# Four engines of one transformer-stack kernel: one merged order of work replaced by an order of its own for each engine

**Profiler page.** The page is one execution under the profiler, slowest core; times in us unless marked ns, Lnnn a source line. Parts: engine busy times, 40 slices in busy tenths (PEclk is TensorE's granted clock), DMA queues, the critical chain, the costliest instruction groups (busy, mean ns, idle before and its releaser), DMA issues.

```text
span 2006.2 us, 37215 instructions
## 1 busy us (share of the span) xinstructions
PE 1770.8 (88%) x14150; PEld 1172.4 (58%) x14150; DVE 1316.3 (66%) x3605; ACT 1109.4 (55%) x3866; POOL 234.6 (12%) x264
## 2 busy tenths in 40 slices
PE   7887988899888998889988998889888998887789
PEld 3555566555665565655656565555665566555456
DVE  5454768667685767767786767766686677757520
ACT  4463845558363855648364764747455583726233
POOL 1001011010211012020110102020110102111100
PEclk9999999999999999999999999999999999999999
DMA  6000000000000000000000000000000000000001
GB/s 197 12 1 18 1 1 1 1 18 1 1 1 6 13 2 1 2 18 1 1 1 1 18 1 1 1 18 1 1 1 1 6 2 1 1 1 1 1 12 33
DMA packets 25718, 20.21 MB, mean 10 GB/s; under 512 B 2307, under 2 KB 23110, under 8 KB 25542
## 3 DMA queue, kind: packets, MB, share of 16 engines
q1 hardware_dynamic: 25320, 17.75, 3.1%
q10 hardware_dynamic: 222, 0.09, 0.0%
HBM read 15.73 MB, written 2.10 MB: 9 GB/s over the span
## 4 chain that ended last, share of the span: by engine, by line
PE 53%; DVE 22%; ACT 19%; issue 4%; POOL 1%; DMA 0%; ACTq 0%; POOLq 0%; DVEq 0%
PE ps L909 14%; PE ps L917 10%; ACT probs L1583 9%; PE ps L968 5%; ACT s_probs L1583 4%; PE ps L1084 4%; DVE neg_max L1850 4%; PE ps L905 3%; PE ps L978 2%; DVE stats L1857 2%; DVE tok L1870 2%; DVE probs L1892 2%; PE ps L1108 2%; PE ps L1059 2%; PE ps L960 1%
## 5 line engine op out<-in xcount | busy, mean ns | idle before, releaser
L1583 ACT ACTIVATE probs<-ps,neg_max 128x128 f32<-128x128 f32 x1024 | 360.4, 387 | 192.0 <-DVE neg_max L1850 191.5
L1583 ACT ACTIVATION_READ_ACCUMULATOR probs<-ps,neg_max 128x1 f32 x1024 | 232.2, 227 | 0.0
L1583 ACT ACTIVATE s_probs<-ps,s_max 128x128 f32<-128x128 f32 x672 | 183.6, 401 | 83.4 <-DVE s_max L1850 83.4
L1850 DVE TENSOR_REDUCE neg_max<-ps 128x4 f32<-128x512 f32 x256 | 164.5, 684 | 91.7 <-PE ps L968 91.6
L720 POOL TENSOR_TENSOR rstd<-var_eps,minus_half 128x4 f32<-128x4 f32 x88 | 90.9, 1033 | 1007.5 <-DVE var_eps L1863 1007.5
L1577 ACT ACTIVATE probsT<-ps 128x512 f32<-128x512 f32 (+1 forms) x270 | 166.3, 641 | 37.0 <-PE ps L978 33.2
L1892 DVE TENSOR_TENSOR probs<-probs,inv 128x512 f32<-128x512 f32 x256 | 178.9, 699 | 8.8
L1857 DVE BATCH_NORM_STATS2 stats<-ps 128x6 f32<-128x128 f32 x352 | 78.0, 284 | 144.4 <-PE ps L917 142.8
L978 PE MATMUL ps<-ident,probs 128*128 128x128 f32 x1024 | 160.1, 281 | 13.3 <-DVE probs L1892 8.4
L978 PEld LDWEIGHTS ps<-ident,probs 128*128 128x128 f32 x1024 | 114.8, 141 | 76.0 <-issue 33.1
L1850 DVE TENSOR_REDUCE s_max<-ps 128x4 f32<-128x512 f32 x168 | 108.1, 685 | 72.9 <-PE ps L1084 72.9
(11 more groups left out here) (302 smaller groups left out, 3436.6 us busy)
## 6 DMA issues: line engine op xcount, KB each, us to landing
x_in<-in_x SPq DMA_DIRECT2D x8, 256.0 KB, 3.0
c_in<-in_ctx SPq DMA_DIRECT2D x8, 256.0 KB, 3.5
skip_in<-in_mask_BxS_ik SPq DMA_DIRECT2D x8, 256.0 KB, 3.7
out<-headsT SPq DMA_DIRECT2D x28, 64.0 KB, 1.8
w_qkv_sa<-in_L_xattn_sa_wv SPq DMA_DIRECT2D x2, 256.0 KB, 5.5
bv_all_sa<-in_L_xattn_sa_bv SPq DMA_DIRECT2D x2, 256.0 KB, 5.9
w_qkv_ca<-in_L_xattn_ca_wq SPq DMA_DIRECT2D x1, 512.0 KB, 3.5
w_qkv_ca<-in_L_xattn_ca_wk SPq DMA_DIRECT2D x1, 512.0 KB, 4.4
```

Of the source, the lines that this page charges most:

```text
L1583: last = A(dst[:, u % dst.shape[1], h * 128:h * 128 + 128], bank(st, (tag, "s", u))[:, h * 128:h * 128 + 128], ACT.Exp, bias=src_max[:, u ...
L1850: V.tensor_reduce(dst[:, u % 2, :], bank(st, (tag, "s", u)).rearrange("p (h k) -> p h k", h=4), AX.X, ALU.max, negate=True).then_inc(max_r ...
```

**Old kernel.**

| | us |
|---|---|
| median of three runs | 2012.43 |
| lowest, highest | 2004.27, 2020.36 |
| profiled execution, span | 2006.2 |
| TensorE (PE) busy | 1770.8 (88%) |
| VectorE (DVE) busy | 1316.3 (66%) |
| ScalarE (ACT) busy | 1109.4 (55%) |
| GpSimd (POOL) busy | 234.6 (12%) |

**Task.**

```python
# L0: E 128, 16 heads of 64
x  = layer_norm(mha(x, x, x, sa..., trg_mask, causal=True) + x)      # "sa", ln1
x  = layer_norm(mha(x, ctx, ctx, ca..., src_mask) + x)               # "ca", ln2
x  = layer_norm(relu(x @ ffn_w1 + b1) @ ffn_w2 + b2 + x)             # ln3
# L1: softmax attention, 16 heads of 8, relu on q, k, v, row mask
x  = attention(relu(x Wq), relu(ctx Wk), relu(ctx Wv)) + x           # "l1"
# L2: linear attention, 8 heads of 16, elu + 1 on q and k
c  = encoder_layer(ctx + ctx)                                        # "en", "enf"
x  = decoder_layer(x, c)                                             # "d0", "d1", "d1f"
# L3: layer norms, softmax attention, 8 heads of 16, then a scan over the tokens
x  = x + mha(layer_norm(x), layer_norm(ctx))                         # "b3", "x3", "l3"
U  = (layer_norm(x) @ W_in.T + b_in) @ Bmat                          # "z3"
s  = silu(s @ A.T) + u_t   for each token;   x + s @ Cmat + mod
```

**Patch.** MAIN_ORDER becomes four lists, one for PE, ACT, DVE and POOL. Each holds the steps of its engine alone, in an order of its own. The exponentials of ScalarE (e) and the maxima of VectorE (m) get steps of their own, one for each head, where before both heads of a pair went with s. The side stream is cut finer (places: 86 for all before; 90 on PE, 64 on ACT, 100 on DVE, 13 on POOL after), and each engine has its own places for it; steps that only marked time are gone. PSUM banks follow from the order on PE. The evicting engine comes from a named set, ON_VECTOR, in place of a rule by parity; the names in the set (odd k and o, all v, f1 and f3) are those that the rule gave to VectorE. No computation is added or dropped; the one new wait of PE is for the loaded weights at a first y.

```diff
-MAIN_ORDER = ("as0 i1 ax0 aq1 ak1 av10 ax1 ak2 at0 as1 av00 av11 aq2 at1 ax2 av01 at2 av02 av03 as2 ak3 ax3 "
-              "av12 ao0 at3 ax4 ax5 ak4 aq3 aq4 as3 ak5 ao1 at4 ax6 at5 ax7 as4 av13 ak6 at6 ao2 ax8 aq5 at7 "
...
+ORDER = {
+    "PE": ("as0 aq1 i1 ak1 av10 ak2 as1 at0 av00 av11 av01 aq2 at1 av02 av03 at2 as2 at3 ak3 ao0 av12 ak4 aq3 "
+            "aq4 as3 ak5 ao1 at5 at4 as4 at6 av13 ak6 ao2 aq5 at8 at7 as5 ak7 aq6 aq7 ao3 at9 as6 ao4 cv00 at11 "
...
+    "ACT": ("aq1 i1 ae0 ae1 ak2 at0 ae2 aq2 at1 ae3 at2 at3 ae4 ae5 ak4 aq3 ao0 aq4 ae6 ae7 at5 at4 at6 ae8 ak6 "
...
+    "DVE": ("am0 am1 ak1 av10 ax0 ax1 am2 av00 av11 av01 am3 ax2 av02 av03 ax3 am4 am5 ak3 av12 ax4 ax5 am6 am7 "
...
+    "POOL": ("y1 n1 y2 n2 y3 i0+").split(),
+}
-SIDE_AT = (3, 4, 8, 8, 11, 14, 16, 18, 21, 24, 24, 28, 29, 32, 33, 35, 36, 38, 42, 43, 44, 46, 46, 52, 53, 53,
...
+SIDE_AT = {
+    "PE": (3, 6, 8, 13, 15, 15, 17, 17, 19, 19, 22, 22, 22, 23, 23, 25, 26, 27, 27, 30, 31, 31, 33, 33, 35, 36,
...
+    "ACT": (3, 4, 6, 7, 10, 10, 11, 13, 13, 13, 13, 16, 16, 18, 20, 20, 21, 23, 26, 26, 28, 31, 31, 31, 32, 35,
...
+    "DVE": (2, 2, 5, 7, 12, 13, 13, 15, 17, 17, 19, 19, 19, 19, 23, 24, 24, 29, 30, 30, 31, 31, 33, 33, 35, 36,
...
+    "POOL": (0, 0, 0, 1, 1, 1, 1, 1, 1, 1, 2, 2, 4),
+}
-        if kind in ("v", "y", "n"):
-            by = "D"
-        elif kind in ("k", "o") or tag in ("ffn", "in"):
-            by = "A" if tag == "in" else "AD"[item[-1] % 2]
-        else:
-            by = "A"
-        order.append((item, bank, by))
+            order.append((item, bank, "D" if kind in ("y", "n") or name in ON_VECTOR else "A"))
...
-            interleave(main(Pass(0)), setup, SETUP_AT)
+            interleave(main(Pass(0)), setup, SETUP_AT[engine])
             for g in range(1, GROUPS):
-                interleave(main(Pass(g)), side(Pass(g - 1)))
+                interleave(main(Pass(g)), side(Pass(g - 1)), SIDE_AT[engine])
...
                 for j in range(PAIRS[tag]):
                     scores(j)
+                    yield
                     if j:
                         outputs(j - 1)
-                    yield
-                    yield
+                        yield
                     for n in range(2):
                         wait_emptied(pe, i, SIDE, (tag, "s", 2 * j + n))
                         for h in range(4):
                             last = nc.tensor.transpose(bank(SIDE, (tag, "t", 2 * j + n))[:, h * 128:h * 128 + 128],
                                                        s_probs[:, n, h * 128:h * 128 + 128], ident[:, :])
                         last.then_inc(filled[SIDE], 1)
+                        yield
                     if j and 2 * j % per == 0:
                         heads_back(i, SIDE, tag, 2 * j // per - 1)
-                    yield
+                        yield
...
                 for j in range(PAIRS[tag]):
                     for n in range(2):
                         exps(i, SIDE, tag, before, 2 * j + n, s_max, s_probs)
-                    yield
+                        yield
...
                     take(i, SIDE, (tag, "t", 2 * j), s_probsT[:, 0, :], ACT.Copy)
                     yield
```

More of the change, by code:

```diff
@@ L68, in main_items @@
             return [(tag, "s", 2 * int(n)), (tag, "s", 2 * int(n) + 1)]
+        if kind in "em":
+            return [(tag, "s", int(n))]
         if kind == "v":
@@ L76, in main_items, with from_the_start @@
     return [("ln" + name[1:], {"y": "y", "r": "norm", "n": "n"}[kind])]
[L79 to L82, removed]
+STEPS = {engine: [main_items(name) for name in names] for engine, names in ORDER.items()}
+NEXT_GROUP = {item for name in ORDER["PE"] if name.endswith("+") for item in main_items(name)} | {("masks", "make")}
+def from_the_start(engine):
+    return sorted((item for step in STEPS[engine] for item in step), key=lambda item: item not in NEXT_GROUP)
+ON_VECTOR = set(
+    ("ak1 av10 av00 av11 av01 av02 av03 ak3 av12 ak5 ao1 av13 ak7 ao3 cv00 ao5 ao7 cv01 cv10 ck1 cv11 cv02 cv03 "
+     "cv12 ck3 cv13 co1 ck5 co3 ck7 co5 co7 f1 f3")
+.split())
 class Pass:
@@ L93 @@
 NO_FILL = ("scale", "norm", "make")
-IDLE = 1
 BUSY = {"ln2": 16}
 PAIRS = {tag: per * G // 2 for tag, (per, _) in SMALL.items()}
-SIDE_AT = (3, 4, 8, 8, 11, 14, 16, 18, 21, 24, 24, 28, 29, 32, 33, 35, 36, 38, 42, 43, 44, 46, 46, 52, 53, 53,
[3 rows of a table removed]
-SIDE_STEPS = len(SIDE_AT)
+SIDE_AT = {
[4 rows of a table added]
+    "ACT": (3, 4, 6, 7, 10, 10, 11, 13, 13, 13, 13, 16, 16, 18, 20, 20, 21, 23, 26, 26, 28, 31, 31, 31, 32, 35,
+            35, 36, 39, 43, 43, 43, 48, 48, 48, 50, 50, 50, 53, 57, 57, 57, 62, 69, 69, 82, 83, 85, 85, 88, 92,
+            92, 93, 93, 95, 95, 95, 95, 95, 95, 95, 95, 95, 96, 98),
+    "DVE": (2, 2, 5, 7, 12, 13, 13, 15, 17, 17, 19, 19, 19, 19, 23, 24, 24, 29, 30, 30, 31, 31, 33, 33, 35, 36,
[4 rows of a table added]
+    "POOL": (0, 0, 0, 1, 1, 1, 1, 1, 1, 1, 2, 2, 4),
+}
 SETUP_STEPS = 9
-SETUP_AT = [n * len(MAIN_STEPS) // SETUP_STEPS for n in range(SETUP_STEPS)]
+SETUP_AT = {"PE": (1, 19, 33, 48, 58, 76, 94, 110, 115),
+            "ACT": (3, 14, 26, 40, 48, 61, 77, 93, 95),
+            "DVE": (2, 18, 29, 43, 54, 72, 82, 96, 100),
+            "POOL": (0, 0, 0, 0, 0, 4, 4, 4, 4)}
 class Stream:
@@ L135, in main_fills @@
     order, n = [], 0
[L136 to L145, removed]
-        else:
-            bank, n = (2, 4)[n % 2], n + 1
-        if kind in ("v", "y", "n"):
-            by = "D"
-        elif kind in ("k", "o") or tag in ("ffn", "in"):
-            by = "A" if tag == "in" else "AD"[item[-1] % 2]
-        else:
-            by = "A"
-        order.append((item, bank, by))
+    for name, step in zip(ORDER["PE"], STEPS["PE"]):
+        for item in step:
+            tag, kind = item[:2]
+            if kind == "s":
+                bank = item[2] % 2
+            elif kind == "o":
+                bank = 3
+            elif kind == "y":
+                bank = 0
+            elif item[:3] == ("ca", "v", 1) and item[3] < 2:
+                bank = (1, 3)[item[3]]
+            else:
+                bank, n = (2, 4)[n % 2], n + 1
+            order.append((item, bank, "D" if kind in ("y", "n") or name in ON_VECTOR else "A"))
     return order
@@ L197, in side_fills @@
     return order
[L200 to L209, removed]
 def last_fills():
@@ L282 @@
 RESIDUALS = {SIDE: ("en", "enf", "d0", "d1", "d1f"), LAST: ("d0", "d1", "d1f"), AHEAD: ("en", "enf")}
-LAST_AT = (0, 0, 1, 5, 8, 10, 15, 16, 19, 21, 23, 24, 25, 26, 27, 32, 35, 36, 39)
+LAST_AT = (1, 1, 2, 6, 9, 11, 16, 17, 20, 22, 24, 25, 26, 27, 28, 33, 36, 37, 40)
 def main_counts():
-    by = {item: by for item, _, by in main_fills()}
-    bank = {item: bank for item, bank, _ in main_fills()}
-    count, filled_at, emptied_at, before, last = {"F": 0, "A": 0, "D": 0}, {}, {}, {}, {}
+    filled_at, emptied_at, before, last = {}, {}, {}, {}
     for p in range(-1, GROUPS):
-        for step in MAIN_STEPS:
+        for step in STEPS["PE"]:
             for i, item in placed(Pass(p), step):
[L294 to L304, removed]
+                filled_at[i.g, item] = len(filled_at) + 1
+                before[i.g, item] = last.get(MAIN.bank[item])
+                last[MAIN.bank[item]] = (i.g, item)
+    for engine in ("ACT", "DVE"):
+        count = 0
+        for p in range(-1, GROUPS):
+            for step in STEPS[engine]:
+                for i, item in placed(Pass(p), step):
+                    if engine == "DVE" and item[1] in ("s", "y", "scale", "make"):
+                        continue
+                    count += 1
+                    emptied_at[i.g, (item[0], "y") if item[1] == "norm" else item] = count
     return filled_at, emptied_at, before
@@ L348 @@
 IDENT_STEPS = 2
-COLUMNS_TURNED_AT = MAIN_ORDER.index("i0+") + 1
-VECTORS_TURNED_AT = 12
+COLUMNS_TURNED_AT = ORDER["PE"].index("i0+") + 1
+VECTORS_TURNED_AT = {"PE": ORDER["PE"].index("aq2"), "DVE": ORDER["DVE"].index("ax2")}
 SETUP_VSTEPS = 19
@@ L354, with interleave @@
 FINAL_GROUPS = [(n, 4) for n in range(0, FINAL_BLOCKS - 4, 4)] + [(FINAL_BLOCKS - 4, 3), (FINAL_BLOCKS - 1, 1)]
[L357 to L361, removed]
+def interleave(main, side, at):
+    done = taken = 0
+    while True:
+        while side is not None and taken < len(at) and at[taken] <= done:
             next(side)
             taken += 1
+        if next(main, "end") == "end":
+            break
+        done += 1
     assert side is None or next(side, "end") == "end"
@@ L580, in column_source, with passes @@
             return I[c].rearrange("(c p) -> c p", p=128)
-        def passes(eng, main, side, setup, last, ahead):
+        def passes(engine, main, side, setup, last, ahead):
             alone(main(Pass(-1)))
-            interleave(main(Pass(0)), setup, SETUP_AT)
+            interleave(main(Pass(0)), setup, SETUP_AT[engine])
             for g in range(1, GROUPS):
-                interleave(main(Pass(g)), side(Pass(g - 1)))
```

(58 more changed lines are left out.)

56 lines of the change are left out of this document (18 added, 38 removed), and 24 rows, old and new, of tables (MAIN_ORDER, ORDER, SIDE_AT).

**Forecast.** The prediction took TensorE to bound the kernel, with some 184 us idle in the passes. A quarter of that, 46 us, was to go: 2012 - 46 gives 1966 us, with a range of 1915 to 2022 us.

**Effect.** New time over old: 0.9484, so faster.

| | before | after |
|---|---|---|
| median, timed side by side, us | 2013.04 | 1909.45 |
| lowest, highest, us | 2004.27, 2020.36 | 1905.32, 1913.06 |
| span of the profiled execution, us | 2006.2 | 1910.6 |

The kernel takes 0.9484 of its time before, with an interval of 0.9453 to 0.9514: 104 us less.

The account below looks back on a forecast made before the run.

Parts of the forecast that it names:

- TensorE bounds the kernel, and no work is changed: In the passes TensorE is busy 223.6 to 223.9 of each 250 us; no matmul, eviction or exponential is removed.
- The last stretch with the scan stays as it is: The scan and the last group behind it, 206 us, keep their order; no change is expected outside the passes.
- A quarter of the passes' idle time goes (46 of 184 us): TensorE idles 26 of 250 us, some 184 us over about 1,740 us of passes; a quarter, 46 us, goes.
- Exponentials in steps of one head let ScalarE's evictions pass, and this is the first lever: On ScalarE, evictions pass between one-head exponentials, cutting TensorE's waits for late evictions (10.6 us); no separate gain given.
- Finer side steps put main work between a transposition and what needs it: On TensorE, finer side steps put main work between a transposition and its user; no separate gain given.
- The way to the other side: orders that fit the chip less well, +45 us: In the passes, ill-fitting orders raise TensorE's idle share from 10.5% to 13%: 2057 us; slower by over 1%: chance 0.16.

**Why the prediction had the direction right, and the size and the first lever wrong.**

**The main cause.** TensorE does the same work in the same busy time (1770.8 us before, 1768.6 us after) and waits 98 us less for other engines (228.6 to 130.2 us over the span); the two profiled spans differ by 95.6 us, the medians by 104. Most of it comes from the side stream. Kernels that keep the old merged order of main steps and free the side stream step by step show it (busy time, waits and half clock are those of one profiled execution each, the last per pass from the third to the seventh):

| us | median | TensorE busy | its waits | at half clock |
|---|---|---|---|---|
| before | 2013.0 | 1770.8 | 228.6 | 0 |
| old main order, common places fitted anew | 2004.7 | 1796.4 | 194.7 | 6.1 |
| and own places for each engine | 1975.6 | 1778.6 | 185.4 | 2.7 |
| and finer side steps | 1947.0 | 1778.6 | 163.7 | 4.1 |
| and a fit without long gaps on TensorE | 1941.9 | 1780.3 | 150.5 | 0 |
| after (own main orders too) | 1909.5 | 1768.6 | 130.2 | 0 |

Of the 29 us that own places took off, 9 are waits and 18 are TensorE's busy time, as less of the work ran at half clock. The last kernel with the old main order took 0.9612 of the time before (0.9588 to 0.9635), and the change 0.9484: 71 to 75 of the 104 us, 78 of the 98 us of waits, and in a pass 10.7 of the 13.0 us (229.9 us before, 219.2 us in it, 216.9 us after). With the finer cut undone in the kernel after and the other places left as they were, it took 1946.7 us, 37 us more. The own orders of main steps, with the places of the set-up steps in the first pass, are left with at most some 32 us: 2.3 us in each pass, and 15 us in the first. Of these 15 some 8 are no work of the orders: the same instructions in the same order took that much longer at a lower granted clock (TensorE busy for 156.9 us instead of 148.6 in the first pass). As none of the fits is the best possible, the share of the main orders is an upper bound, and how the parts split is known to no better than a fit is.

**TensorE bounds the kernel, and no work is changed.** Right. The count of matmuls is the same, and busy time of the four engines moved by 6 us at most.

**The last stretch with the scan stays as it is.** Right: in its 206 us TensorE is busy for 175.1 us, where it was 173.9 us.

**A quarter of the passes' idle time goes (46 of 184 us).** This is the step that failed. About half went: 26 us idle of 250 became 14.2 and 10.8 us, and all waits together fell by 98 us. The quarter was no reading of the rows; it was a discount for latency of the side chains and for new waits, and no row gave its size. What the trace before did show is that no group of waits held more than 18 us of the 228.6, that from the second to the seventh pass none stood longer than 1.7 us, and that VectorE and ScalarE were busy for 71% and 61% of a window. Such short gaps closed when steps were moved: the output of the linear attentions went from 17.6 to 3.2 us of wait, the keys from 12.0 us to nothing, the wait of the side scores for ScalarE's evictions of side probabilities from 10.7 us to nothing. Some waits grew, for the side stream's normed rows from 15.6 to 23.7 us and for the main stream's from 5.0 to 10.3 us. The new main orders are not shown to be the reason: with the old main order the first of the two was 14.3 to 26.9 us, depending on the places, and the second 7.1 to 18.4 us.

**Exponentials in steps of one head let ScalarE's evictions pass, and this is the first lever.** Wrong as the main cause. With only those exponentials moved, ScalarE's wait for maxima fell from 191.5 to 113.1 us and the kernel took 2072.3 us, 1.0278 of before (1.025 to 1.0305): the side probabilities came later, and TensorE's wait for them went from 10.7 to 43.8 us. Two other kernels took 1947 us each, and in them ScalarE waited 177.4 and 71.3 us for maxima: this wait does not go with the time. ScalarE is not the bounding engine, and its waits cost nothing unless TensorE stands for them; the one stretch in which TensorE stood 0.94 us for an eviction was a true instance of a small term (10.6 us in all, 1.3 us after). The kernel that gained has steps of one head too, with all other steps fitted around them; what they give there was not measured.

**Finer side steps put main work between a transposition and what needs it.** Right in direction: with the old main order the finer steps took the kernel from 1975.6 to 1947.0 us and TensorE's waits from 185.4 to 163.7 us; taken from the kernel after, without a new fit, they cost 37 us.

**The way to the other side: orders that fit the chip less well, +45 us.** It didn't happen in the change, but it is a real mechanism and was priced too low. The new places in the old main order took 2281.1 us (+13%), the new main orders with the old places 2167.6 us (+7.4%), TensorE's new order as one merged list for all 2223.0 us (+10%). The price is more than the added waits, because of the clock: against before, TensorE waited 154, 104 and 129 us more in these three and was busy for 108, 47 and 71 us more with the same matmuls. In a pass they have 32.8, 13.0 and 20.5 us at half clock (third to seventh), where before and after have none.

**What to carry to other kernels.**

In a kernel of several static queues with one bounding engine, add up that engine's waits over the span by what released them; when they are many and short, with no one above a tenth of the sum and the other engines well below full, freedom of order can take a good part of them (here 98 of 229 us), and what gave most here was to fit the places of the background work, with places of its own for every engine and with that work cut fine. Fit all queues together, and don't judge a part of such a change by itself: each half of this one alone made the kernel 7 to 13% slower. Judge a new order by the waits of the bounding engine and by its granted clock, not by how much less another engine waits.

**What the runs showed of the hardware.**

A short stand of TensorE can cost more than itself, when a stretch at half clock follows it. The kernel with the old order and common places fitted anew has this in a pass (start, length, engine, line, instruction):

```profile
753.12 1.02 PE L900 MATMUL ps<-w_qkv_ca,cT 128*128 128x512 f32 x2
756.12 0.66 PE L896 MATMUL ps<-ident,tok 128*128 128x128 f32 x4 [1.97 <-DVE tok L1838]
756.84 1.19 PE L900 MATMUL ps<-xT_b,w_qkv_ca 128*128 128x512 f32 x2
758.09 2.07 PE L900 MATMUL ps<-x1T,w_sq 128*128 128x512 f32 x2
```

Windows of the same kernel around it:

```profile
751.00:757.80 6.80, 4.77 (x23) 2.51 (x22) 5.13 (x18) 0.00 (x0) 1.04 (x1) 1.00 0.00 0
757.80:761.20 3.40, 3.34 (x9) 2.07 (x9) 0.93 (x2) 0.96 (x2) 1.73 (x2) 0.50 0.00 0
761.20:768.00 6.80, 6.39 (x51) 4.78 (x50) 5.85 (x17) 4.38 (x19) 0.00 (x0) 1.00 0.00 0
```

TensorE stood 1.97 us for VectorE's normed rows; soon after it the granted clock was 0.50 for a stretch of 3.4 us, the 1.2 GHz level, with TensorE busy throughout, and then 1.00 again. Two matmuls of 512 columns took 2.07 us there and 1.02 us at full clock. The same comes back pass after pass: between 190 and 1700 us that kernel has eleven such stretches, and each began less than 2 us after the end of a stand of 1.85 to 1.97 us. Two more stands of that length had none. Over the kernel TensorE's busy time was 1796.4 us instead of 1770.8, so that 26 of the 34 us of waits that the better places saved were given back; this is why that kernel gained 10 us only. The granted clock of the short stretches read here was 0.50 or 1.00. The Trainium skill has the clock gate in two states, which pass half of the pulses or all of them, with nothing between while no more than two cores of a die are busy (TensorE: Matmul & The Clock Gate, Part 1); by that rule, which the windows above agree with, a window that reads 0.94, as those of the worst kernel do, is a mix of stretches at full and at half clock. The length of a stand does not settle it. In the kernels before and after TensorE stood for up to 1.7 and 1.4 us in the second to the seventh pass, without a stretch at half clock there; in the kernel with the old order and own fine places (1947 us) such stretches followed stands of 1.3 to 1.7 us. What sets the two apart is not shown.
